# A graph network with an expert layer on one core: weight bounds on VectorE instead of GpSimd, ScalarE normalises, TensorE adds a bias and fills a wait

**Profile.** The page is one execution under the profiler, slowest core; times in us unless marked ns, Lnnn a source line. Parts: engine busy times, 40 slices in busy tenths (PEclk is TensorE's granted clock), DMA queues, the critical chain, the costliest instruction groups (busy, mean ns, idle before and its releaser), DMA issues. The chain is left out here.

```text
span 3181.9 us, 55441 instructions
## 1 busy us (share of the span) xinstructions
PE 2998.3 (94%) x17989; PEld 1694.3 (53%) x17989; DVE 1990.0 (63%) x5193; ACT 927.7 (29%) x2064; POOL 268.5 (8%) x380
## 2 busy tenths in 40 slices
PE   6999996789999999999999999999999999988998
PEld 4777774344444444444444444444444444446776
DVE  8999997655555555555554555555466666667776
ACT  4898887011111111111111111111111111116554
POOL 0000000840000000000000000000000000004342
PEclk9999987899999999999999999999999999998999
DMA  4333324322222212222222222222222222211000
GB/s 129 92 92 92 92 82 125 112 85 71 71 71 71 71 61 70 71 71 71 71 71 71 71 71 71 69 68 67 69 82 82 82 82 82 82 37 44 21 24 26
DMA packets 136730, 233.87 MB, mean 74 GB/s; under 512 B 12805, under 2 KB 107140, under 8 KB 136610
## 3 DMA queue, kind: packets, MB, share of 16 engines
q1 hardware_dynamic: 131666, 217.53, 21.1%
q0 software_dynamic: 4944, 14.81, 1.7%
HBM read 186.58 MB, written 45.74 MB: 73 GB/s over the span
## 5 line engine op out<-in xcount | busy, mean ns | idle before, releaser
L1637 PE MATMUL bank<-tab,region 128*128 128x512 f16 x9604 | 2151.5, 381 | 13.9 <-DVE tab L949 13.6
L1637 PEld LDWEIGHTS bank<-tab,region 128*128 128x128 fp8e4 x9604 | 941.8, 98 | 1071.8 <-DVE tab L949 17.8
L1288 ACT ACTIVATE tab<-later 128x539 fp8e4<-128x539 uint8 x588 | 336.1, 675 | 1.9 <-DVE later L866 1.9
L1050 DVE SCALAR_TENSOR_TENSOR region<-bank,c_back,later 128x256 f32<-128x256 f32 x196 | 94.8, 484 | 360.5 <-PE bank L1595 360.5
L833 DVE TENSOR_SCALAR region<-iota_w,src_col,src_w 128x540 bf16<-128x540 int16 x858 | 310.8, 415 | 0.4 <-issue 0.3
L1391 ACT ACTIVATE sd<-mv,eps_c 128x1 f32<-128x1 f32 x196 | 57.8, 295 | 833.0 <-DVE mv L1057 833.0
L1045 DVE TENSOR_TENSOR region<-bank,region 128x256 f16<-128x256 f32 x196 | 83.3, 425 | 283.0 <-ACT region L1387 283.0
L1387 ACT ACTIVATE region<-bank 128x256 f16<-128x256 f32 x196 | 75.1, 383 | 584.8 <-PE bank L1585 584.8
L695 POOL DMA_DIRECT2D region<-in_x x49 | 26.4, 540 | 2116.5 <-DVE tab L1075 2115.1
L1720 PE MATMUL bank<-tab 128*128 128x384 f16 (+1 forms) x816 | 139.5, 326 | 30.4 <-DVE tab L1147 26.8
L1595 PE MATMUL bank<-later,region 128*128 128x256 f16 x1176 | 161.7, 274 | 0.9 <-DVE region L1045 0.9
(11 more groups left out here) (237 smaller groups left out, 2709.0 us busy)
## 6 DMA issues: line engine op xcount, KB each, us to landing
region<-adjacency SPq DMA_DIRECT2D x196, 784.0 KB, 4.3
adjacency<-tab SPq DMA_DIRECT2D x12, 3136.0 KB, 13.6
region<-in_x POOLq DMA_DIRECT2D x48, 128.0 KB, 2.3
out<-region SPq DMA_DIRECT2D x48, 128.0 KB, 1.7
tab<-in_x SPq DMA_DIRECT2D x1, 6016.0 KB
dstf<-in_L_ffn_W POOLq DMA_DIRECT2D x16, 256.0 KB, 3.7
srcf<-in_L_ffn_W POOLq DMA_DIRECT2D x16, 256.0 KB, 3.9
tab<-in_L_ffn_W SPq DMA_DIRECT2D x4, 512.0 KB, 5.2
```

Source lines behind the costliest of these rows:

```text
L1050: tile_own.done(v.scalar_tensor_tensor(out=Z, in0=bank[4][:, 0:D], scalar=c_back[:, ds(n, 1)], in1=bias[:], op0=ALU.mult, op1=ALU.add))
L1288: ins = a.activation(stage[h][:, :, slot, f * LANES:f * LANES + n], counts[:, :, 0:n], ACT.Copy, saturate=False)
L1637: ins = mm(acc[a][:, :], A_s[:, a, m, :], tab[:, here + m, :], start=m == 0, stop=m == T - 1)
```

**Starting point.**

- time, median of 3 runs: 3183.35 us (3171.54 to 3184.22)
- the profiled execution, its own time: 3183.52 us
- its span: 3181.9 us
- TensorE matmul busy: 2998.3 us (94%)
- VectorE busy: 1990.0 us (63%)
- ScalarE busy: 927.7 us (29%)
- GpSimd busy: 268.5 us (8%)

**Task.**

```python
def reference(x, src, dst, ...):            # x: 6250 x 256 f32, 100,000 edges
    x = x + gnn(layernorm(x), src, dst, ...)
    x = x + ffn(layernorm(x)[None], ...)[0]
    return x

def gnn(x, rows, cols, W_in, b_in, Wl, bl, Wg, bg, gamma, beta):
    dinv = rsqrt(segment_sum(ones, rows) + 1)[:, None]
    h = x @ W_in + b_in
    for l in range(4):
        msg = segment_sum((h * dinv)[cols], rows) * dinv
        ctx = mean(h, axis=0) @ Wg[l] + bg[l]
        z = relu((h + msg) @ Wl[l] + bl[l] + ctx)
        h = layernorm(z) * gamma[l] + beta[l]
    return h

def ffn(x, Wr, br, W1, b1, W2, b2, gamma, beta):   # 8 experts, 256 -> 512 -> 256
    logits = mean(x, axis=1) @ Wr + br             # one set of weights for all rows
    rw = softmax(softmax(logits) * scale)          # scale: capacity limit
    top_w, top_i = top_k(rw, 2);  top_w = softmax(top_w)
    xf = x.reshape(N, D)
    h = gelu(xf @ W1[e] + b1[e]);  y = h @ W2[e] + b2[e]
    out = sum over the two chosen e of top_w * y
    return layernorm(out + x) * gamma + beta
```

**Change tried.**

- **Weight bounds.** GpSimd's scan is gone. In the first layer ScalarE issues two contiguous loads of 256 KB for every three tiles, and VectorE takes the absolute maximum of each. The bounds come from the maxima; no root is taken of them.
- **Experts.** ScalarE makes `xf` in place of VectorE. VectorE adds beta to `H` in place of GpSimd. b2 goes into `down` as one more matmul of three bfloat16 rows. GpSimd only makes the inverse root. The transposes of a group are issued earlier on TensorE, and the low parts on VectorE too.
- **Hand-over from router to experts.** The first expert's load is issued before the second index is read, the first split comes ahead of the scales, and TensorE runs 36 matmuls of zeros in between.
- **Start.** The first tile of `x` is loaded ahead of the weights, the rest in six pieces; the weights' rows come in three loads instead of sixteen; `bg` is loaded and added after the first stage.

The diff, cut to its core:

```diff
+FILL = 36
@@ sync
+            sp.wait_ge(raw_set, 2)
+            sp.dma_start(X[:, 0, :], x[0:P, :]).then_inc(x0_in, 16)
             sp.dma_start(Win_s[:], W_in.rearrange("(k p) f -> p k f", p=P)).then_inc(wts_in, 16)
             sp.dma_start(bin_s[:], b_in.rearrange("(o f) -> o f", o=1).to_broadcast([P, D])).then_inc(wts_in, 16)
-            for s, v in ((gam, gamma), (bet, beta), (blg, bl), (bg_s, bg)):
-                for l in range(LAYERS):
-                    sp.dma_start(s[:, l, :], v[l:l + 1, :].to_broadcast([P, D])).then_inc(wts_in, 16)
+            for c in range(MLOOP):
+                t, n = 1 + c * XT, XT if c < MLOOP - 1 else XT - 1
+                sp.dma_start(X[:, t:t + n, :], x[t * P:(t + n) * P, :].rearrange("(t p) f -> p t f", p=P)).then_inc(x_in[c], 16)
+            sp.dma_start(X[0:LAST, T - 1, :], x[(T - 1) * P:N, :]).then_inc(x_in[MLOOP - 1], 16)
+            for s, v in ((gam, gamma), (bet, beta), (blg, bl)):
+                sp.dma_start(s[:], v.rearrange("(o l) f -> o l f", o=1).to_broadcast([P, LAYERS, D])).then_inc(wts_in, 16)
...
-            chosen = [sp.value_load(topi[0:1, a:a + 1], min_val=0, max_val=EX - 1) for a in range(TOP)]
-            for a, e in enumerate(chosen):
+            chosen = []
+            for a in range(TOP):
+                e = sp.value_load(topi[0:1, a:a + 1], min_val=0, max_val=EX - 1)
+                chosen.append(e)
                 sp.dma_start(W1_s[:, a * KC:(a + 1) * KC, :],
                              W1[ds(e, 1), :, :].rearrange("o (k p) f -> p (o k) f", p=P)).then_inc(w1_in[a], 16)
@@ gpsimd
-            fetch(0)
-            for c in range(len(pieces)):
-                fetch(c + 1)
-                m = sums[c // each]
-                hold(pool, scan_in[c % 2], (c // 2 + 1) * 16)
-                square(scan_s[c % 2])
-                if c:
-                    pool.wait_ge(scan_done, c)
-                nc.gpsimd.tensor_tensor(m, m, scan_s[c % 2].rearrange("p (e c) -> p e c", e=EX),
-                                        ALU.add).then_inc(scan_done, 1)
...
-            def residuals(t):
-                r = rows(t)
-                if t >= 3 * SUP:
-                    pool.wait_ge(y_taken, t - 3 * SUP + 1)
-                hold(pool, xf_ready, t + 1)
-                nc.gpsimd.tensor_tensor(xfb[0:r, t % (3 * SUP), :], xf_s[0:r, t % (2 * SUP), :], b2c[0:r, :],
-                                        ALU.add).then_inc(pre_done, 1)
-                nc.gpsimd.tensor_tensor(H[0:r, t, :], H[0:r, t, :], fbet[0:r, :], ALU.add).then_inc(pre_done, 1)
...
+            for t in range(T):
+                rsqrt(t)
@@ vector, a tile of a layer
                     v.tensor_tensor(uT[:, 1, :, :], T3[3], uT[:, 0, :, :], ALU.subtract).then_inc(uT_split, 1)
+                    if first and a in (1, 2):
+                        dve.wait_ge(scan_in[a - 1], i * 16 + 16)
+                        v.tensor_reduce(w_lim[:, ds(i + (a - 1) * 2 * EX, 1)], scan_s[a - 1], AX, ALU.max,
+                                        apply_absolute_value=True).then_inc(scan_done, 1)
@@ scalar, a tile of the first layer
+                    if isinstance(l, int) and l == 0 and s == 0:
+                        act.wait_ge(scan_done, i * 2 + 2)
+                        for b, w in enumerate((W1, W2)):
+                            a.dma_start(scan_s[b], w.rearrange("e a b -> (e a b)").rearrange("(c p f) -> c p f", p=P, f=SCAN)[
+                                ds(i, 1), :, :].rearrange("o p f -> (o p) f")).then_inc(scan_in[b], 16)
@@ scalar, experts
+            def xf(t):
+                r = rows(t)
+                if t >= 4 * SUP:
+                    act.wait_ge(y_taken, t - 4 * SUP + 1)
+                a.activation(xf_s[0:r, t % (4 * SUP), :], H[0:r, t, :], ACT.Identity, scale=rstd_all[0:r, t:t + 1],
+                             bias=off_all[0:r, t:t + 1]).then_inc(xf_ready, 1)
@@ vector, experts
-            def xf(t):
-                r = rows(t)
-                if t >= 2 * SUP:
-                    dve.wait_ge(xfT_done, t - 2 * SUP + 1)
-                    dve.wait_ge(pre_done, 2 * (t - 2 * SUP) + 1)
-                v.tensor_scalar(xf_s[0:r, t % (2 * SUP), :], H[0:r, t, :], mv_all[0:r, t, 0:1], rstd_all[0:r, t:t + 1],
-                                ALU.subtract, ALU.mult).then_inc(xf_ready, 1)
...
+                own.done(v.tensor_tensor(Zn[0:r], H[0:r, t, :], fbet[0:r, :], ALU.add))
...
+            def b2_rows():
+                few = slice(0, 3)
+                dve.wait_ge(b2_in, 16 * TOP)
+                own.done(v.tensor_scalar(b2c[few], b2_s[few, 0, :], b2_scale[few, 0:1], None, ALU.mult))
+                own.wait()
+                own.done(v.scalar_tensor_tensor(out=b2c[few], in0=b2_s[few, 1, :], scalar=b2_scale[few, 1:2], in1=b2c[few],
+                                                op0=ALU.mult, op1=ALU.add))
+                own.wait()
+                rest = b2c[few]
+                for k in range(3):
+                    own.done(v.tensor_copy(b2_part[few, k, :], rest))
+                    own.wait()
+                    if k < 2:
+                        own.done(v.tensor_tensor(b2_rest[few, k, :], rest, b2_part[few, k, :], ALU.subtract))
+                        own.wait()
+                        rest = b2_rest[few, k, :]
...
+                dve.sem_inc(ew_ready, 1)
...
                 mine(0)
                 mine(1)
-                if in_group(i - 2) == SUP:
+                if late:
                     gathered((i - 1) * SUP - 1)
+                turned(0)
                 mine(2)
...
                 mine(4)
+                turned(1)
                 mine(5)
+                turned(2)
...
                 if i == 0:
+                    b2_rows()
                     for a in range(TOP):
                         w2_low(a)
@@ tensor
+            for k in range(FILL):
+                mm(bank[7][:, 0:P], zero_b[:], zero_b[:], start=True, stop=True)
...
                 if i == 0:
                     pe.wait_ge(w2_split, TOP)
+                    pe.wait_ge(ew_ready, 1)
                 else:
                     pe.wait_ge(y_taken, t - SUP + 1)
+                mm(bank[5 + u][0:r, 0:D], ones_b[0:3, 0:r], b2_part[0:3, 0, :], start=True, stop=False)
...
                     for f in part:
                         up(i, f)
-                    if u == SUP - 1 and u < in_group(i + 1):
-                        turn((i + 1) * SUP + u)
+                    for k in ((0,), (1, 2), ())[u]:
+                        if k < in_group(i + 1):
+                            turn((i + 1) * SUP + k)
                     if u < in_group(i - 1):
                         down((i - 1) * SUP + u)
-                    if u < SUP - 1 and u < in_group(i + 1):
-                        turn((i + 1) * SUP + u)
```

More of the change, by code:

```diff
@@ L57 @@
 MLOOP = (T - 1) // (2 * MG)
+XT = 2 * MG
 PLANES = 3
@@ L71 @@
 DIV = -(-2048 // LANES)
-CONSTS = 12
+CONSTS = 13
 SUP = RING
 GR = LOOP + 1
+FILL = 36
 ZSCALE = 1024.0
@@ L160, in build @@
         xfT = scratch(2 * KC * SUPW, first).bitcast(F16).rearrange("p (b a k n) -> p b a k n", b=2, a=2, k=KC)
-        xf_s = scratch(2 * SUP * D, first).rearrange("p (u f) -> p u f", f=D)
         b2_s = scratch(TOP * D, first).rearrange("p (a f) -> p a f", a=TOP)
         b2c = scratch(D, first)
+        b2_part = scratch(3 * D // 2, first).bitcast(BF16).rearrange("p (k f) -> p k f", k=3)
+        b2_rest = scratch(2 * D, first).rearrange("p (k f) -> p k f", k=2)
         dstf = sb("dstf", [P, COLS])
@@ L250, in build @@
         blg, gam, bet = (layer_rows[:, k * LAYERS:(k + 1) * LAYERS, :] for k in range(3))
-        xfb = layer_rows[:, 0:3 * SUP, :]
+        xf_s = layer_rows[:, 0:4 * SUP, :]
+        b1_all = sb("b1_all", [P, EX, FC])
+        ones_b = sb("ones_b", [P, P], BF16)
+        off_all = sb("off_all", [P, T])
+        w_lim = sb("w_lim", [P, 4 * EX])
+        b2_scale = sb("b2_scale", [P, TOP])
         e_lim = sb("e_lim", [P, 3 * EX])
-        e_root = sb("e_root", [P, 3 * EX])
         e_bound = sb("e_bound", [P, 2 * EX])
@@ L317, in build @@
         x0_in = sem("x0_in")
-        x_in = sem("x_in")
+        x_in = [sem(f"x_in{c}") for c in range(MLOOP)]
         const_set = sem("const_set")
@@ L412, in build @@
         lim_sum = sem("lim_sum")
-        lim_root = sem("lim_root")
+        b1_in = sem("b1_in")
+        off_set = sem("off_set")
         sel_ready = sem("sel_ready")
@@ L428, in build @@
         xfT_split = sem("xfT_split")
-        pre_done = sem("pre_done")
         g_high = sem("g_high")
@@ L492, in layers @@
         def layers(eng, one):
-            with eng.Fori(0, LAYERS - 1) as l:
+            one(0, 0, False)
+            with eng.Fori(1, LAYERS - 1) as l:
                 one(l, l * T, False)
@@ L642, in _ @@
             pool.wait_ge(tab_ready, T)
[L644 to L669, removed]
@@ L683, in _ @@
[L683 to L690, removed]
             def again(t, i, u, r):
@@ L837, in hots @@
```

(172 more changed lines are left out.)

48 lines of the change are left out of this document (18 added, 30 removed).

**Effect.** Faster: a run takes 1.7% less time than it did.

| | before | after |
|---|---|---|
| time, median of 4 runs | 3180.54 us (3171.54 to 3184.22) | 3126.16 us (3124.66 to 3127.05) |
| ratio | | 0.9833, 95% interval 0.9810 to 0.9855 |
| span of the profiled execution | 3181.9 us | 3124.4 us |
| GpSimd busy | 268.5 us | 77.9 us |
| VectorE busy | 1990.0 us | 1942.9 us |

What follows compares the result with a forecast made beforehand. TensorE was taken to bound layers and experts, except where VectorE's chain comes late. Scan -40, experts' waits -22, bias +6, b2 rows +4, hand-over -4, start -3 sum to -59 us: 3124 us, range 3105 to 3148.

Steps and rivals of the forecast that it cites:

- The main cause: First layer, about 560 to 680 us: GpSimd's scan stretches VectorE's operations and lowers TensorE's clock; removing it gives 40 us.
- the bias matmul: Experts' down: 49 added matmuls for b2 at 0.12 us each, +6 us.
- the hand-over from the router to the experts: Between router and first expert matmuls: the zeros and the reordered split should return about 4 us.
- a start-up that stays: First 10 us of the scan, from about 560 us: not counted as gain, leaving 110 us times 0.4.
- VectorE's new work: First layer: VectorE's new maxima fall into its wait for the product and should cost nothing.
- The feared late loads: First layer: pieces land late, VectorE holds each of 32 tiles; +160 us, about 3284 us; slower by over 0.5%: 0.03.
- The waits of the experts: Experts: of TensorE's 26.8 us waiting for the low part, earlier transposes and VectorE freed of GpSimd's adds remove about 22.
- the b2 rows: Ahead of the second weights' split: a chain of some eleven small steps, +4 us once.
- The start: Program start: earlier load of x and additions taken out give 3 us.
- The step that failed: Hand-over: first 18 matmuls take 5.18 us against 3.09 at full clock; zeros and reordered split should return about 4.

**Why the sum came out, and which of its steps did not.**

The forecast was 59 us less, 3124 us, counted from 3183 us; measured were 54 us less, 3126.16 us against 3180.54, and 57.5 us less in the two profiled executions. The main cause is the one that it named. Two of its smaller steps were wrong by some 13 us together (9 in the bias matmul, 4 in the hand-over from the router to the experts), and gains that it didn't count, some 12 us, offset them: 5 us ahead of the first layer, 5.5 us in the experts and 1.7 us at the start, the last not settled. So that the sum came within 5 us is in part luck.

**The main cause: GpSimd's arithmetic during the first layer.** Before the change GpSimd squared and summed the experts' weights there, and VectorE's operations with two operands in SBUF took 0.8 to 1.5 us in the mean instead of 0.4 to 0.5. TensorE then waited for `U` (30.5 us over the span), and its granted clock was 0.84 in the window from 640 to 660 us. The forecast said 40 us; the first layer went from 604.3 to 564.9 us, 39.4 less. With the 5.1 us ahead of the layer (below) this cause makes 44.5 of the 57.5 us. That it is the arithmetic is shown twice: with the arithmetic alone left out of the kernel before, the first layer takes 565.5 us and the program 3140.32 us (ratio 0.9885, 0.9868 to 0.9902); with the loads alone left out the layer still takes 588.5 us, 24.7 more than a later layer. The loads matter only beside the arithmetic: GpSimd issues them in between, the scan lasts to 680 us instead of 641, and the delay is 40.5 us. The Trainium skill has a rule for this (SBUF — State Buffer, "Who interferes with whom"): a VectorE instruction with two SBUF inputs contends with a GpSimd instruction that reads SBUF, a tensor_scalar can through its two-port mode, and one with at most one SBUF input outside such a mode does not. The trace agrees: an add of two SBUF tiles went from 426 to 1512 ns, a tensor-scalar from 294 to 1326, and an add with one operand in PSUM stayed at 411 (422 when GpSimd is quiet).

**What was left out: the stretch ahead of the first layer.** The forecast counted the scan from about 560 us on and set its first 10 us aside as a start-up that stays, but GpSimd begins at 547 us, ahead of the first layer. The stretch from the degrees (VectorE's read of the row sums) to the layer's first bias add fell from 43.6 to 38.5 us. It is the same cause, since it falls to 38.9 us with the arithmetic left out of the kernel before and stays at 43.7 us with the loads left out: VectorE's splits of the layers' weights were stretched too, to 1.83 us in the median where 0.75 is normal.

**VectorE's new work.** The maxima were said to cost nothing, as they fall into VectorE's wait for the product. The changed first layer takes 564.9 us, 1.2 more than a later one, with all 32 maxima of 0.68 us (22 us) in it. The feared late loads, with VectorE held in every tile, did not come: TensorE was busy throughout from 560 to 680 us, at the full clock, and VectorE has no wait for a load in the first layer.

**The waits of the experts: right in size, half wrong in cause.** 22 us of TensorE's waits for the low part were to go, through the earlier transposes and through VectorE's freedom from GpSimd's adds. They went from 26.8 to 2.4 us; 22.9 of the 26.8 lay in the groups of three tiles, and none is left there. With the old order put back into the changed kernel the experts' part took only 2.2 us longer and the waits stayed away, so the order is not what took them away; what it gave was 0.29 us a group in another place. With GpSimd's two adds a tile put back on top of that, waits of 1 us a group returned, VectorE's last operation of a tile went from 485 to 844 ns, and the part took 21.4 us more. Some 8 us of these have another cause (the first 18 adds kept GpSimd from an inverse root that VectorE needed); the other 13, 0.84 us a group, are VectorE held beside GpSimd's adds. Without GpSimd's adds the old order has no such waits; whether the new order beside them would have been enough was not tried.

**The bias matmul: the term that was mis-sized.** 49 matmuls were put at 0.12 us each, 6 us, by the spacing of their neighbours. They are the matmuls that add b2 in `down`. Each made its tile 0.31 us longer (3.77 against 3.46 us for a short `up` and a `down`), 15 us in all. The row count is the cause: with 128 rows in place of three (zeros beyond the third) each costs 0.11 us, close to the forecast, and the span falls by 8.9 us.

**The hand-over: forecast -4 us, and +4 for the b2 rows; the outcome was +1.5 us for both.** From the router's mean to the first `down` it took 33.7 us before and 35.2 after. The first `up` starts 1.3 us sooner and its 18 matmuls take 3.12 us instead of 5.18, but the first `down` waits for VectorE's split of the second weights, which comes behind the b2 rows (4.1 us of VectorE, from 2836.6 to 2840.7 us). So TensorE waits 4.2 us, the granted clock is 0.83 in the window from 2840 to 2860 us, and the first 24 matmuls of `down` take 5.26 us, which the forecast did not count: 2.5 us more than at full clock. The step that failed is that the 36 matmuls of zeros, which raise TensorE's clock for the first `up`, shorten the path. Left out, they change the span by 0.1 us and the start of the first `down` by 0.12 us: what sets it is VectorE and ScalarE, not TensorE's speed in the first `up`. That b2 rows made elsewhere would give the 4 us back was not tried.

**The start: forecast -3 us, the two traces show -4.7.** VectorE's first one-hot is made 1.0 us sooner, and its wait of 2.8 us for `x` is gone. But the same stretch, up to the degrees, lasted 516.3 to 517.1 us in four traces with the changed start and 523.2 us in a fifth, where the unchanged start gave 520.5 to 521.2 in three; so how much of these 4.7 us the change gave is not settled.

**What to carry to other kernels.**

Work that GpSimd does with both operands in SBUF, off the critical path, can still set the end if VectorE is on that path: look for VectorE operations whose mean duration differs between two stretches of the same code, and sort them by where their operands lie. Here a cheaper form of the work on VectorE itself (22 us of maxima, in its waits) left the first layer 1.2 us longer than a later one, where GpSimd's squares and sums had cost 44 us in all. Before matmuls of zeros that raise TensorE's clock are counted as a gain, ask what ends its next wait; and give a small accumulating matmul as many rows as its neighbours have.

**What the runs showed of the hardware that was not expected.**

A matmul of 3 rows among matmuls of 128 costs more than one of 128 rows: 0.31 us against 0.11 us a piece, as neither its own weights nor those of the matmul behind it are loaded ahead. The Trainium skill (TensorE: Matmul & The Clock Gate, "The mechanism") has it, from traces, that a weight load overlaps a running matmul only when the row group differs; the same section lets a load go ahead, too, that targets a background weight buffer. The measurement differs from the first of these, and decides: loads of 128 rows, all in the same rows, run ahead of their matmuls, under those before them (a load at 3089.40 us for a matmul at 3089.56, while the matmuls of `up` ran from 3087.61 to 3089.72). Where a matmul of three rows stands among those of 128, its load and the next one begin only 0.01 us ahead of their matmuls (3098.29 and 3098.50 us). Why that is so is not shown.

GpSimd's own issuing of loads hardly disturbed VectorE as long as it did no arithmetic: with 32 loads alone the first layer took 565.5 us, 1.7 us more than a later one. Between arithmetic the same loads made the delay 16 us larger.
